# Four-layer graph network on one core: the layers' count products take four destination tiles, in pieces of five source tiles

**Profiler page.** One profiled execution on the slowest core, in us unless ns is written; L12 is line 12 of the kernel. 1 busy time (PEld: TensorE's weight loads), 2 busy tenths in 40 slices (PEclk: granted clock), 3 DMA queues, 4 the chain that ended last, 5 costly groups with the idle time before them and its releaser, 6 DMA issues. The chain is left out here.

```text
span 1628.1 us, 29026 instructions
## 1 busy us (share of the span) xinstructions
PE 1295.9 (80%) x7410; PEld 1059.6 (65%) x7410; DVE 1227.1 (75%) x3576; ACT 1038.6 (64%) x2427; POOL 1004.7 (62%) x1145
## 2 busy tenths in 40 slices
PE   4576776899999879999999997637877777877395
PEld 3343444688878668998899895326766656666363
DVE  7899996677877655398553114669999999999876
ACT  1577776788888437454277544548787777777144
POOL 4777777777777121445585440577777777777453
PEclk9789887999999999999899997958889988989755
DMA  6344444798975036455355551467777777777311
GB/s 189 120 138 149 151 132 157 256 302 295 295 258 150 27 140 225 163 196 177 133 192 190 184 184 36 147 183 237 239 233 231 233 232 231 233 231 220 121 44 37
DMA packets 107662, 296.85 MB, mean 182 GB/s; under 512 B 22145, under 2 KB 39637, under 8 KB 107388
## 3 DMA queue, kind: packets, MB, share of 16 engines
q1 hardware_dynamic: 49004, 139.91, 26.9%
q0 software_dynamic: 32192, 77.55, 16.5%
q10 hardware_dynamic: 26320, 77.63, 13.1%
HBM read 206.25 MB, written 88.76 MB: 181 GB/s over the span
## 5 line engine op out<-in xcount | busy, mean ns | idle before, releaser
L219 POOL DMA_INDIRECT fr_ring<-table,src_i x392 | 384.7, 981 | 140.1 <-issue 117.6
L1677 POOL DMA_INDIRECT e_kv<-kv_table,src_i x366 | 349.0, 954 | 111.7 <-issue 111.4
L1698 PE MATMUL e_ps_c<-kv_all,e_hot 128*128 128x256 f32 x1300 | 328.7, 419 | 109.5 <-ACT e_kv L1760 90.4
L1698 PEld LDWEIGHTS e_ps_c<-kv_all,e_hot 128*128 128x128 f32 x1300 | 274.3, 213 | 163.8 <-issue 119.1
L914 POOL CAST ly_af<-ly_au 128x640 fp32r<-128x640 uint16 x240 | 163.2, 728 | 126.4 <-DVE ly_part L1319 61.4
L1740 ACT ACTIVATE e_hot<-e_names,e_node_no 128x128 f32<-128x128 f32 x650 | 195.3, 388 | 59.1 <-DVE e_row L1817 59.1
L595 PE MATMUL fe_ps<-fe_space 128*128 128x400 bf16 x591 | 153.9, 409 | 73.7 <-DVE fe_space L686 58.8
L595 PEld LDWEIGHTS fe_ps<-fe_space 128*128 128x128 bf16 x591 | 86.6, 146 | 140.9 <-issue 111.4
L686 DVE TENSOR_SCALAR fe_space<-fe_space,fr_key 128x400 bf16<-128x400 f16 x591 | 162.6, 339 | 3.9 <-PE fe_ps L595 3.0
L980 PE MATMUL ly_ps<-ly_af,ly_x_high 128*128 128x256 f32 (+1 forms) x650 | 161.2, 289 | 2.4 <-POOL ly_af L914 2.4
L980 PE MATMUL ly_ps<-ly_af,ly_x_low 128*128 128x256 f32 (+1 forms) x650 | 157.6, 284 | 0.0
(11 more groups left out here) (416 smaller groups left out, 2776.3 us busy)
## 6 DMA issues: line engine op xcount, KB each, us to landing
ly_au<-edge_counts SPq DMA_DIRECT2D x88, 800.0 KB, 4.6
sums_att<-e_row ACTq DMA_DIRECT2D x56, 532.0 KB, 5.6
q_starts<-fe_space SPq DMA_DIRECT2D x56, 476.0 KB
e_qs<-q_starts SPq DMA_DIRECT2D x56, 476.0 KB, 4.4
fe_edge<-in_edgesT ACTq DMA_DIRECT2D x98, 256.0 KB, 3.7
edge_counts<-fe_space ACTq DMA_DIRECT2D x25, 800.0 KB
fr_ring<-table,src_i POOLq DMA_INDIRECT x392
e_kv<-kv_table,src_i POOLq DMA_INDIRECT x366, 3.7
```

Source lines behind the costliest of these rows:

```text
L219: pool.indirect_dma_start(f.ring[:, n % RB, t, 0:D], None, tab[0][:, :], bass.IndirectOffsetOnAxis(ap=src_i[:, at:at + 1].bitcast(U32), ax ...
L1677: pool.indirect_dma_start(kv[n % KS][:, t, :], None, kv_table[:, :], bass.IndirectOffsetOnAxis(ap=src_i[:, at:at + 1].bitcast(U32), axis=0 ...
L1698: last = nc.tensor.matmul(chosen, hot[k % 2][:, a, :], kv_all[:, a, :], start=(a == 0), stop=(a == NT - 1))
```

**Starting point.**

- median of 3 runs: 1630.75 us (1628.28 to 1630.95)
- the profiled execution's own time: 1629.84 us
- its span, mean granted TensorE clock: 1628.1 us, 0.888
- busy share of the span: PE, DVE, ACT, POOL: 80%, 75%, 64%, 62%
- products of the three aggregations (line 980): 1950 matmuls, from 651.4 to 988.1 us
- loads of counts (`ly_au`), KB each, median us from issue to landing: 88 of 800 KB, 4.6

**Task.**

```python
def _sage_conv(h, src, dst, W_self, W_neigh, b, n_nodes):
    agg = segment_sum(h[src], dst)              # sum over the incoming edges
    deg = segment_sum(ones, dst)
    return h @ W_self + (agg / maximum(deg, 1)) @ W_neigh + b
# L1: h = relu(sage0(x)); h = relu(sage1(h)); h / norm(h)
# L2: h = x * rsqrt(clip(deg_out, 1)); agg = segment_sum(h[src], dst); agg @ W ; * rsqrt(deg_in); batch norm ...
```

**Patch.** A product takes four destination tiles (512 columns). A layer is cut into 35 pieces, each of five source tiles by four destination tiles (by one for the last group); a piece is loaded by itself into one of the three slots, converted by itself, and its slot of `af` (seven of them) is free as soon as its ten products are done. GpSimd converts three pieces of five; ScalarE converts two of five in the first layer and one of five behind it, VectorE the fifth one there. VectorE no longer reduces converted tiles: it adds the pieces as loaded, in uint16, and reduces one 128 x 3200 array at the end. The first eight pieces of a layer are sources 0 to 19 of the first two groups; their last sources follow. Turning, correcting and evicting are still done by pairs, those of two pairs together behind the group's last piece.

```diff
-AF = 3
+AF = 7
+QN = 4
+NQ = -(-NT // QN)
+PC = NT // NS
+PIECES = NQ * PC
-LATE = 4
+LATE = 2 * PC - 2
...
-                au, af = ring("au", [P, NT, P], U16, AS), tensor("af", [P, AF, 2, NT, P], F32R)
+                au, af = ring("au", [P, NT, P], U16, AS), tensor("af", [P, AF, NS, QN, P], F32R)
+                two = ring("two", [P, 2, NS, P], U16, 2)
+                degrees = wm[:, W_E:W_S0, :].rearrange("p a f -> p (a f)").bitcast(U16)[:, 0:NT * P].rearrange("p (a e) -> p a e", e=P)
...
+                def piece_at(s):
+                    i = s % PIECES
+                    order = [(0, j) for j in range(PC - 1)] + [(1, j) for j in range(PC - 1)] + [(0, PC - 1), (1, PC - 1)]
+                    return order[i] if i < 2 * PC else (i // PC, i % PC)
...
+                def maker(s):
+                    i = s % PIECES % PC
+                    if s < 2:
+                        return "pool"
+                    if s < PIECES:
+                        return "act" if i in (1, 3) else "pool"
+                    return {1: "act", 3: "dve"}.get(i, "pool")
...
+                def known_by(g):
+                    q = quad(g)
+                    return PC * (q + 1) + 8 if g == last_of_quad(g) else PC * q + 10
...
-                def counts_free(eng, m):
-                    g = group(m) - AF
-                    if g >= 0:
-                        c.ready(eng, "agg", g)
-                        for k in tiles(g):
-                            if in_degrees(k):
-                                c.ready(eng, "deg", k - LATE)
+                def counts_free(eng, s):
+                    c.free(eng, "used", s, AF)
...
 # SyncE
-                                made(sp, before_it if before_it < 2 else before_it - NC)
+                                gone = before_it if before_it < 2 else before_it - NC
+                                made(sp, gone)
+                                if in_degrees(gone):
+                                    c.ready(sp, "half" if four_wide(gone) else "deg", fours(gone) if four_wide(gone) else gone - LATE)
...
+                                sp.dma_start(loaded_piece(s).rearrange("p m a e -> p m (a e)"),
+                                             cnt[here[0]:here[-1] + 1, :, rows.start * P:rows.stop * P].rearrange("m p f -> p m f")).then_inc(landed[q % AS], 16)
...
 # GpSimd
-                                    for a in range(0, NT, NS):
-                                        part_in = pool.tensor_copy(counts_of(m)[:, a:a + NS, :], au[at_load(m) % AS][:, a:a + NS, :])
+                            for i in range(len(dst_tiles(s))):
+                                part_in = pool.tensor_copy(counts_of(s)[:, :, i, :], loaded_piece(s)[:, i, :, :])
...
 # TensorE
-                                    nc.tensor.matmul(ps_a[g % 2][:, 0:width(g)], piece[:, a, :], af[:, g % AF, 0:len(tiles(g)), a, :],
-                                                     start=(a == 0 and k == 0), stop=False)
+                                for k, piece in enumerate(source[layer]):
+                                    last = nc.tensor.matmul(here, piece[:, a, :], af[:, s % AF, i, 0:len(dst_tiles(s)), :],
+                                                            start=(a == 0 and k == 0), stop=False)
+                            last.then_inc(c["used"], 1)
...
+                        for layer in range(3):
+                            g = layer * NG
+                            for s in range(layer * PIECES, (layer + 1) * PIECES):
+                                q, j = piece_at(s)
+                                aggregate(s)
+                                if (q, j) == (0, 1) and layer > 0:
+                                    product(g - 1)
...
+                                elif q >= 2 and j in (1, 3):
+                                    product(g + 2 * (q - 1) + j // 2)
+                                elif q >= 2 and j == PC - 1:
+                                    finish(range(g + 2 * q, g + min(2 * q + 2, NG)))
...
 # ScalarE
-                                        nc.scalar.activation(counts_of(m), au[at_load(m) % AS][:, :, :], ACT.Copy).then_inc(c["by_act"], 1)
+                                nc.scalar.activation(counts_of(s).rearrange("p a m e -> p m a e"), loaded_piece(s), ACT.Copy).then_inc(c["by_act"], 1)
...
 # VectorE
-                                    dve.tensor_reduce((deg_out if k == 0 else part)[:, :], counts_of(m).bitcast(F32), AX.X, ALU.add).then_inc(c["deg"], 1)
+                        def halve(s):
...
+                                dve.tensor_tensor(two[k % 2][:, :, :, :], loaded_piece(s)[:, 0:2, :, :], loaded_piece(s)[:, 2:4, :, :], ALU.add).then_inc(c["half"], 1)
+                        def fourth(s):
...
+                                dve.tensor_tensor(two[k % 2][:, 0, :, :], two[k % 2][:, 0, :, :], two[k % 2][:, 1, :, :], ALU.add).then_inc(c["fourth"], 1)
+                        def gather(s):
...
+                                    dve.tensor_tensor(rows, rows, two[k % 2][:, 0, :, :], ALU.add).then_inc(c["deg"], 1)
...
+                                dve.tensor_reduce(deg_out[:, :], degrees, AX.X, ALU.add).then_inc(deg_s, 1)
...
+                                    dve.tensor_copy(counts_of(s).rearrange("p a m e -> p m a e"), loaded_piece(s)).then_inc(c["by_dve"], 1)
```

More of the change, by code:

```diff
@@ L761, in layers @@
                 c0 = Counts(sem, "n0", "tr ht up hid down res stat var std rstd norm high low")
-                c = Counts(sem, "dl", "by_pool by_act agg left right tr at mm near sum h h2 high low deg total sq root floor inv res stat var std rstd shift norm part corr_high corr_low chosen picked spread rowed")
+                c = Counts(sem, "dl", "by_pool by_act by_dve used half fourth deg agg left right tr at mm near sum h h2 high low sq root floor inv res stat var std rstd shift norm part corr_high corr_low chosen picked spread rowed")
                 landed = [sem(f"dl_landed{s}") for s in range(AS)]
@@ L828, in group, with quad_part @@
                     return m // NT * NG + m % NT // 2
+                def quad_part(g):
+                    at = g % NG % 2 * 2 * P
+                    return ps_a[quad(g) % 2][:, at:at + width(g)]
                 def width(g):
                     return len(tiles(g)) * P
[L833 to L848, removed]
-                def counts_free(eng, m):
-                    g = group(m) - AF
-                    if g >= 0:
-                        c.ready(eng, "agg", g)
-                        for k in tiles(g):
-                            if in_degrees(k):
-                                c.ready(eng, "deg", k - LATE)
+                def quad(g):
+                    return g // NG * NQ + g % NG // 2
@@ new lines, in made, with newly_known, in_degrees @@
+                def made(eng, s):
+                    who = maker(s)
+                    eng.wait_ge(c[f"by_{who}"], sum(maker(k) == who for k in range(s + 1)))
+                def known_by(g):
+                    q = quad(g)
+                    return PC * (q + 1) + 8 if g == last_of_quad(g) else PC * q + 10
+                def newly_known(g):
+                    return range(known_by(g - 1) + 1 if g > 0 else 0, min(known_by(g) + 1, 3 * PIECES))
+                def in_degrees(s):
+                    return LATE <= s < PIECES + LATE
@@ L859, in at_load, with four_wide, fours @@
+                def four_wide(s):
+                    return len(dst_tiles(s)) == QN
+                def fours(s):
+                    return sum(four_wide(k) for k in range(LATE, s))
+                def counts_free(eng, s):
+                    c.free(eng, "used", s, AF)
                 def at_load(m):
@@ L888, in _ @@
                     def _(sp):
-                        for q in range(NC + 3 * NT):
+                        for q in range(NC + 3 * PIECES):
                             before_it = q - AS
@@ L927, in _ @@
                                   allow_small_or_imprecise_dtypes=True).then_inc(numbered, 1)
-                        convert(0)
+                        for s in range(2):
+                            convert(s)
                         for n in range(NT):
                             low0(n)
[L931 to L936, removed]
+                        for s in range(2, 3 * PIECES):
+                            if maker(s) == "pool":
+                                convert(s)
+                            for g in range(2 * NG):
+                                if low_after(g) == s:
+                                    low(g)
                     @block.tensor
@@ L967, in _, with aggregate @@
                         pe.wait_ge(copied, 1)
[L969 to L979, removed]
-                                    nc.tensor.matmul(ps_a[g % 2][:, 0:width(g)], piece[:, a, :], af[:, g % AF, 0:len(tiles(g)), a, :],
-                                                     start=(a == 0 and k == 0), stop=False)
+                        def aggregate(s):
```

(42 more changed lines are left out.)

138 lines of the change are left out of this document (92 added, 46 removed).

**Estimate beforehand.** The prediction took TensorE to set the pace in all three layers. From 1630.75 us it subtracted 12.6 for wider products and 10 for freeing VectorE, giving 1608 us, with 1595 to 1621 us in 8 of 10 cases.

**Effect.** About level: a run takes 0.28% less time than it did.

| | before | after |
|---|---|---|
| median, 12 runs each | 1630.85 us | 1626.68 us |
| ratio, with its 95% interval | | 0.9972 (0.9959 to 0.9984) |
| profiled execution: own time, span | 1629.84, 1628.1 us | 1623.8, 1621.9 us |
| mean granted TensorE clock | 0.888 | 0.890 |

What follows compares the result with a forecast made beforehand.

Steps and rivals of the forecast that it cites:

- wider products: All three layers: per layer 600 products of 256 columns become 300 of 512, saving 4.2 us a layer, 12.6 us in all.
- VectorE freed: Second and third layer starts: cheaper out-degree sums end GpSimd's 61.4 us of waiting that starves TensorE; 10 us won.
- the pitch of a product: TensorE in the layers: one 512-column product estimated at 0.213 + 0.013 = 0.226 us, instead of 0.24 us.
- VectorE's sums: Out-degrees on VectorE: 16-bit additions take near 55 us in all instead of 87 us of reductions.
- 16-bit additions at the rate of one found in another stage: VectorE's out-degrees: from 0.684 us for 1,024 elements, 1,280 + 640 + 640 elements take about 1.8 us a piece.
- The rival that was named: Loads: 1,280-byte runs through three slots bring a piece only every 3.0 us, ending about 1640 us; slower overall given 0.06.
- The idle stretches: TensorE at layer starts, around 770 and 800 us: unused time and low clock of roughly 15 us, 10 counted as won.
- more work would now cover the chain from one layer to the next: Between layers: more work covers the chain, supporting 10 us won of roughly 15 us idle and low-clock time.

**Why the prediction was wrong: both terms were paid back, one by a collision and one by the regrouping.**

The forecast was 1630.75 - 12.6 (wider products) - 10 (VectorE freed) = 1608 us; the kernel took 1626.7. The direction was right, and so was the pitch of a product. The measured outcome is a sum of three parts, by ratios to the kernel before: 0.21% (3.5 us) from VectorE's relief, 0.68% (11 us) from the width, and 0.61% (10 us) lost to the new arrangement of pieces and groups. The parts come from three kernels between the two, each left without some of the work, and add up to the measured 0.28% by construction; each is known to about 4 us, so that the relief is not told apart from nothing and the other two are. Two steps of the forecast failed. The main cause of the miss, 10 of its 18 us, is that the new arrangement of pieces and groups was put at nothing. The second, 6.5 us, is that VectorE's sums were put at 55 us instead of 87, and took 83, so that freeing it won 3.5 us where 10 were counted. The width makes the last 1.6 us, within its uncertainty.

**On VectorE: two-source additions and GpSimd's conversions hold each other up.** The forecast took 16-bit additions at the rate of one found in another stage, 0.684 us for 1,024 elements, and came to 1.8 us a piece. That rate holds roughly while GpSimd does nothing. Beside GpSimd's casts both take longer. The timeline of VectorE of the changed kernel shows both (x2 is two instructions):

```profile
706.43 1.92 DVE L1398 TENSOR_TENSOR ly_two<-ly_two 128x640 uint16<-128x640 uint16 x2
...
712.54 0.49 DVE L1411 TENSOR_TENSOR wm<-wm,ly_two 128x640 uint16<-128x640 uint16 x1
```

and GpSimd in the same time (12 casts in 12.86 us, where without additions a cast takes 0.72 us; then two subtractions; then it rests for 0.64 us, from 712.08 to 712.72):

```profile
697.00 12.86 POOL L967 CAST ly_af<-ly_au 128x640 fp32r<-128x640 uint16 x12 [4.76 <-DMA ly_au<-edge_counts]
709.82 2.26 POOL L974 TENSOR_TENSOR ly_h_low<-ly_shared,ly_h_high 128x256 fp32r<-128x256 f32 x2
712.72 4.38 POOL L967 CAST ly_af<-ly_au 128x640 fp32r<-128x640 uint16 x4 [0.64 <-DMA ly_au<-edge_counts]
```

At 706 us GpSimd casts and an addition takes 0.96; at 712.5 us it rests at first and an addition of the same size takes 0.49. The trace has 55 additions of 640 elements on lines 1398 and 1411: the eight that met no instruction of GpSimd took 0.47 to 0.49 us, and the forty that ran wholly beside one took 0.93 us in the mean. With all additions left out the cast fell from 1.117 to 0.720 us in the first layer; with reductions of one source in their place, VectorE as busy, it fell to 0.743. So VectorE was hardly relieved: in the first layer it is busy for 74 of 114 us, where it was for 84 of 112, and leaving its sums out takes 15 us off the kernel before and still 12 us off the changed one. The Trainium skill says so, in SBUF — State Buffer, section "Who interferes with whom": a VectorE instruction with two inputs in SBUF contends with a GpSimd instruction that reads SBUF, one with a single input outside the two-port modes does not. The traces agree (0.96 against 0.49 us, 1.117 against 0.743), and the forecast had overlooked it. How much of the 12 us the collision costs, and how much the additions would cost without it, no run separates: the single-source reductions remove the collision, but each holds its loaded piece for 2.8 us, and that kernel took 1634.9 us. Additions cut long lose less of VectorE's time: one of 3,200 elements per tile in the old arrangement took 2.00 us (an estimate for one alone is 1.8, from 0.48 us for 640 elements and 0.81 for 1,280 beside no instruction of GpSimd), 48 us in all against 74. That kernel took 1623.5 us, 0.60% or 10 us less than the kernel before by ratio, although GpSimd's cast took 1.09 us in it too.

**How that reached the end.** VectorE does its work in order. Its addition to the layer's product came late and ScalarE waited for it (5.69 us). Then ScalarE converted two pieces, with 2.31 us of waiting for the second one's load in between (a slot for loads is free only when VectorE's first addition has read it too), and waited for VectorE once more, 0.57 us. Only then did it make the copies that TensorE's next product needs. ScalarE's timeline:

```profile
704.55 0.42 ACT L1202 ACTIVATE ly_shared<-ly_shared 128x256 f32<-128x256 f32 x1 [5.69 <-DVE ly_shared L1385]
705.00 0.42 ACT L1205 ACTIVATE ly_h_high<-ly_shared 128x256 fp32r<-128x256 f32 x1
705.32 2.33 ACT L1168 ACTIVATE ly_af<-ly_au 128x2560 fp32r<-128x2560 uint16 x1
709.97 2.35 ACT L1168 ACTIVATE ly_af<-ly_au 128x2560 fp32r<-128x2560 uint16 x1 [2.31 <-DMA ly_au<-edge_counts]
...
713.40 0.42 ACT L1202 ACTIVATE ly_shared<-ly_shared 128x256 f32<-128x256 f32 x1 [0.57 <-DVE ly_shared L1385]
...
714.17 0.37 ACT L1181 ACTIVATE ly_shared<-ly_ps 128x256 f32<-128x256 f32 x1
```

and TensorE at its end:

```profile
714.59 0.71 PE L1078 MATMUL ly_ps<-wm,ly_shared 128*128 128x128 f32 x4 [1.33 <-ACT ly_shared L1181]
```

Six such waits make 8.3 us in the changed kernel, where two made 1.9 us in the one before. With the additions left out this one is gone and so are two others; three stay and make 4.9 us. Those belong to the new arrangement: with products of 256 columns they make 4.3 us. The forecast looked for what the freed VectorE would stop delaying; it should have asked what stands ahead of each product's operands on ScalarE.

**The width.** The forecast estimated 0.226 us for 512 columns and 12.6 us in all. The pitch is 0.227, and with the additions out of the way a kernel with two products of 256 columns took 1626.9 us against 1615.9 with one of 512: 11 us. This term was right as a price.

**What was left out of the sum: the arrangement.** The forecast gave the pieces and the groups of two pairs no cost on TensorE. The changed kernel without additions and with 256-column products is 0.61% (10 us) slower than the kernel before without its reductions (1617.2 us). In their traces most of the loss is in the second layer, 115.0 against 108.4 us, where TensorE waits 3.1 us for ScalarE (2.0 for a copy, 1.1 for a conversion) and 0.2 us in the other. These waits are 2.9 of the 6.6 us; what makes the rest stays open. Spacing the products at a layer's start and making the copies early gave 1612.8 us and longer runs in the loads 1612.4 us, both against 1615.9, each at the edge of its interval; copies alone gave nothing. The two were not tried together in that kernel; in a complete one with ScalarE's sums, the longer runs added to the spacing gave nothing (1620.5 against 1619.4 us).

**The rival that was named**, loads in runs of 1,280 bytes that make a piece late, was not the strongest way: the loads took 4.9 us from issue to landing, and with runs of 5,120 bytes the changed kernel took 1625.4 us, 1 to 3 us less. GpSimd waited 105 us for loads, but TensorE waited only 3.7 us for converted pieces in all three layers, so most of that was slack. Three slots for pieces against more were not tested.

**The idle stretches.** The forecast counted 10 of about 15 us of idle time and low clock as won. Leaving the reductions out of the kernel before won 15 us, so the reading of that trace was right: its second layer shrank from 122.2 to 108.4 us. The change won only 5.3 us there, with the wider products in it, and lost 2.4 us in the first layer. Without the additions its first two layers take 110.4 and 111.9 us instead of 114.0 and 116.9, so the additions cost both. The forecast also held that more work would now cover the chain from one layer to the next; the wait of 2.1 us in the second layer stands with the additions and without them.

**A version that uses this** lets ScalarE sum the pieces that it converts itself (13 of 35), makes its copies early, spaces the products, and cuts the last groups as 3 and 2 tiles instead of 4 and 1. It took 1615.1 us, 0.9900 (0.9885 to 0.9915) of the kernel before. The parts do not add up simply: the sums alone gave 1621.0, the groups alone 1626.2 and with the sums 1622.6 us, the sums with spaced products 1619.4.

**What to carry to other kernels.**

Before moving work onto VectorE in a cheaper form, ask how many of its inputs lie in SBUF and what GpSimd does meanwhile: a short two-source addition beside a stream of casts cost twice its own time and slowed the casts by half. One long addition lost less of its own time but slowed the casts as much, and one reduction with a single source left the casts alone but held its piece longer, so price what each waits for and not only how long it runs. When a change has several parts, test the ceiling of each by leaving the disputed work out of both kernels: here that showed how much of the relief and of the width was being paid back, and in which layer. And a wider product pays only if the copies that stand between two products are ready in order; count the work ahead of them on the engine that makes them.

**What the runs showed of the hardware that was not expected.**

- A 640-element 16-bit addition took 0.47 to 0.49 us while GpSimd did nothing and 0.93 us in the mean beside its instructions; one of 1,280 elements took 0.81 and 1.01 us. So a short addition pays more for the meeting, 0.45 us against 0.20.
- Products whose weights have 128 columns and whose moving operand has 128 follow each other every 0.11 us (18 steps in 2.01 us from 754.24 us on, in the kernel with sums on ScalarE and early copies), hardly faster than those of 256 columns (0.12), while those whose weights have 13 columns follow each other every 0.06 us. So at 128 columns the load of the weights sets the pace, and not the product. The Trainium skill, TensorE: Matmul & The Clock Gate, section "LDWEIGHTS (loading the stationary operand)", gives a load as its columns divided by 1.2, 0.107 us for 128 by its formula, and the 0.11 us of the traces agrees.
- The granted clock fell without an idle stretch. In the kernel with sums on ScalarE and early copies, TensorE is busy in all of these windows, and the clock goes to its lower level (1.2 GHz) while it works on the one-tile group at the end of the first layer:

```profile
750.00:755.00 5.00, 5.00 (x34) 4.38 (x33) 1.85 (x3) 4.01 (x18) 2.86 (x4) 1.00 0.94 279
755.00:760.00 5.00, 5.00 (x31) 4.79 (x30) 3.23 (x6) 0.74 (x3) 3.39 (x4) 0.68 0.55 153
760.00:765.00 5.00, 5.00 (x23) 4.66 (x23) 2.63 (x4) 3.90 (x12) 3.95 (x4) 0.50 0.37 126
765.00:770.00 5.00, 5.00 (x21) 4.57 (x21) 3.32 (x7) 1.07 (x4) 1.51 (x3) 0.50 0.94 300
```

The thin group does not do it alone. Thirteen traces of the changed arrangement end their first two layers with such a group: in 22 of these 26 groups it runs for 8.7 or 8.8 us at the full clock, and in four (this one, and one each in the kernels with early copies alone, with longer runs, and with ScalarE's sums and the new layout in DRAM) for 13.5 to 14.0 us at a clock of 0.59 to 0.62, in which TensorE is idle for 0.04 us at most. So an execution can lose 5 us there or not, which is more than several of the differences above; what decides it stays open. Doing away with the thin group gave nothing that could be told apart (1626.2 against 1626.7 us).
